# Layer 3 of a four-layer stack by double pairs of heads, with two query banks, two score banks and weight loads by halves

### What does this kernel compute?

```python
def _cross_attention(q_in, kv_in, wq, bq, wk, bk, wv, bv, wo, bo, bias_k, bias_v):
    b, q_len, _ = q_in.shape
    t = kv_in.shape[1]
    qh = (q_in @ wq + bq).reshape(b, q_len, H, K)
    kh = (kv_in @ wk + bk).reshape(b, t, H, K)
    vh = (kv_in @ wv + bv).reshape(b, t, H, K)
    kh = jnp.concatenate([kh, jnp.broadcast_to(bias_k, (b, 1, H, K))], axis=1)
    vh = jnp.concatenate([vh, jnp.broadcast_to(bias_v, (b, 1, H, K))], axis=1)
    scale = jnp.sqrt(jnp.asarray(K, q_in.dtype))
    logits = jnp.einsum('bqhk,bthk->bhqt', qh, kh) / scale
    weights = jax.nn.softmax(logits, axis=-1)
    ctx = jnp.einsum('bhqt,bthk->bqhk', weights, vh).reshape(b, q_len, H * K)
    return ctx @ wo + bo

def _forward(x, xf_1, xf_2, ...):
    res = x
    h = _layer_norm(x, ln1_scale, ln1_offset)
    x = res + _cross_attention(h, xf_1, wq1, bq1, wk1, ...)
    res = x
    h = _layer_norm(x, ln2_scale, ln2_offset)
    x = res + _cross_attention(h, xf_2, wq2, bq2, wk2, ...)
    h = _layer_norm(x, ln_mlp_scale, ln_mlp_offset)
    h = jax.nn.gelu(h @ w_fc1 + b_fc1, approximate=False) @ w_fc2 + b_fc2
    return x + h
```

### What does the change do?

In layer 3, two pairs are a double. VectorE sums, inverts and multiplies the softmax weights of two pairs in one instruction each (a tile of 128 x 520 and one of 128 x 512 in place of two of 128 x 260 and 128 x 256). TensorE turns four blocks in one step, ScalarE copies them with one instruction (128 x 512), and TensorE mixes a double in one step. The buffers of exponentials, weights and turned weights hold the same bytes; what held two pairs in turn now holds one double. Scores and queries have two banks of PSUM each, the second shared with the keys and the values, so those wait for the last scores and queries of the attention before. Each weight block of 512 KB is loaded as two halves with a semaphore each, in the order of the new string LOADS. The strings that order the steps are new for all four engines, in the layers before layer 3 as well.

```diff
@@ -83,18 +83,20 @@
     "tensor":
-        "aaaaakaaaaakkaaaaeararikrkkrerkkrreerekrkkrkrkskskkfhkfkhkkfkkhkffhfhhfkhfhbbkkkkkkkkkkkkkbkkbkkbkbb"
-        "bkfhkkkkkkfkhfhkkkkkkkfkhfhkkkkfkkhkkkqkkqlkqlpqvlpovlqpovlqpovlqpovlpqvolpvopkvookkkkkfkkhkkkqkqlql"
-        "pqvloplvqpovlqpovpqlvqlpolvpovopvoolfhlllllllllllll",
+        "aaaaakaaaaakkaaaaarkkrarikrekkrerreerkkrkkrkrkskskkfkhfkkhkfkkheffhfhhfkhfhbbkkkkkkkbkkkkkkbkkkbkbbb"
+        "kfkhkkkkkfkkhfhkkkkkkkfkhfkkhkkkfkkkhkkkkqqqllqqllpqvllqpoovqpollvopovokookkkkfkkkkhkkkqqlqlqqllpqvl"
+        "qpollvoqpolvopovooolfhlllllllllllll",
     "scalar":
-        "aaaaaakaaaeieaiskeekassskkfhkefhfhefhwwkxwkbxkbxbbbwxbwkwfxhkwxfhwxfhxkkfhwxwqwqlqxplvwpqlvxwqlpxvwp"
-        "lqvxwkqlpvpxlqvxplvwwpxvxxwkfhwxwqxqwlqplvqwlpwxvqplxvlwpqxvpwqlkqvlpxvpwlvxpxvxfhwllll",
+        "aaaakaaaaakesiaiekakssskefkehfhefewhfhwkwxbxkbxbkbbbwxxwkwfhkxfhxkwfwhwkfxhxwkqwqwqwlxlqqwpllqwvvllp"
+        "xxqvvpqxllvvwxpxvwvxxwkfwhxwqwkqwqxllqwqpwllqvvqxlwplxvvqlxpxlvvpwxvxvxwfhxllll",
     "vector":
-        "aaaaeaaaaeaarrrrrrrkrrrrrkrrrrarsksfhkffhkhffhfhhfhkbbkbbkbbbkfhfhfkhfhkfhkfhfhklllplpvlplvpvlpklvpv"
-        "lpvlpvvlfhfhkllpllpvlplvplvpvklplvplvpvvlfhfhllll",
+        "aaaaeaaaaaearrrrrkrrrrrrrkrrrrarkssfkhfkfhhffhfhhfhkbbbkbbkbbfhkfhfkhfhkfhfkfhhklklllpllpllvpvvvllpv"
+        "vvvlffhkhlklllpllplvvlplvvlpvvvvlfhfhllll",
     "gpsimd":
-        "akkedaaarrrrrrerrrsswexwxxwwxwbbwxwxxwllxwxwwxwxwxwxwxxwwxxllwxwxwxwwwxxwxwxxwllxwx",
+        "akkedaaarrrrrrrrresswewxxxwwwbbxwxxwwlxlwxwxwwwwwxxxxxwxwxxlwlwxwwwxwwxwxxxxxwllwxx",
 }
+
+LOADS = "0101010101010100010101010101110101000101010101011101010101"
@@ -205,7 +207,7 @@
         ge = end.take(FT, T)
-        r3 = sb("r3", [P, 2, 3, 2 * J])
+        r3 = sb("r3", [P, 3, 2, 2 * J])
         raw = sb("raw", [P, RAW_RING, WP])
@@ -297,7 +299,7 @@
         PRODUCTS = A1
-        QB, SB3, TB, OB, CB, F1B = A0, A1, R0, R1, B0, (A0, A1)
+        QB, SB3, TB, OB, CB, F1B = (A0, VB3), (A1, KB), R0, R1, B0, (A0, A1)
@@ -316,7 +318,12 @@
-        mixed_values = ps[:, CB:CB + 2, 0:T].rearrange("p t (hd q) -> p t hd q", hd=2)
+        mixed_values = [ps[:, CB:CB + 2, i * T:(i + 1) * T].rearrange("p t (hd q) -> p t hd q", hd=2) for i in range(2)]
+
+
+        def keys_before(m):
+
+            return LATE_PAIR if m < PAIRS else ALL_PAIRS
@@ -324,7 +331,7 @@
         vb_in = [sem(f"value_biases_loaded_{i}") for i in range(VB_RING)]
-        raw_in = [sem(f"raw_weights_loaded_{i}") for i in range(RAW_RING)]
+        raw_in = [[sem(f"raw_weights_loaded_{half}_{i}") for i in range(RAW_RING)] for half in range(2)]
@@ -410,13 +417,13 @@
-            def load_unit(n):
+            def load_half(n, half):
...
                 if n >= RAW_RING:
-                    sp.wait_ge(s["lo_made_0"], n - RAW_RING + 1)
-                    sp.wait_ge(s["lo_made_1"], n - RAW_RING + 1)
-                load(raw_in[n % RAW_RING], (raw[:, n % RAW_RING], {"kv": kvw, "qo": qow, "fc1": fc1, "fc2": fc2}[kind][m]))
+                    sp.wait_ge(s[f"lo_made_{half}"], n - RAW_RING + 1)
+                part = {"kv": kvw, "qo": qow, "fc1": fc1, "fc2": fc2}[kind][m][:, half * WP // 2:(half + 1) * WP // 2]
+                load(raw_in[half][n % RAW_RING], (raw_half(n, half), part))
@@ -442,14 +449,19 @@
-            for n, (kind, m) in enumerate(UNITS):
-                if n == RAW_RING:
+            next_unit = [0, 0]
+            for half in map(int, LOADS):
+                n = next_unit[half]
+                next_unit[half] += 1
+                if n == RAW_RING and half == 0:
                     for j in range(J):
...
                     load(brow_in, (brow[:], rows3.partition_broadcast(P)))
-                load_unit(n)
-                if kind == "kv":
+                load_half(n, half)
+                kind, m = UNITS[n]
+                if kind == "kv" and half == 1:
                     load_vrow(m)
+            assert next_unit == [len(UNITS)] * 2
             for j in range(J):
@@ -680,7 +692,7 @@
                     if t >= 1:
-                        pe.wait_ge(s["pT_read"], t * PAIRS)
+                        pe.wait_ge(s["pT_read"], t * PAIRS // 2)
                         pe.wait_ge(s["rest_added"], t)
@@ -795,6 +807,8 @@
                             pe.wait_ge(s["k_read"], m)
+                            if m == LATE_PAIR:
+                                pe.wait_ge(s["less_made"], PAIRS)
                             if m == SPLIT_PAIR:
@@ -812,6 +826,8 @@
                             pe.wait_ge(s["v_read"], m)
+                            if m == LATE_PAIR:
+                                pe.wait_ge(s["q_read"], PAIRS)
                         if n == 2:
@@ -823,16 +839,16 @@
                     pe.wait_ge(s["q_read"], m + 1)
-                    pe.wait_ge(s["k_read"], m + 1)
+                    pe.wait_ge(s["k_read"], keys_before(m) if m % 2 else m + 1)
                     if m == 0:
                         pe.wait_ge(s["kbias_made"], 1)
-                    if m >= 1:
-                        pe.wait_ge(s["less_made"], m)
+                    if m >= 2:
+                        pe.wait_ge(s["less_made"], m - 1)
                     for hd in range(2):
...
                                 at = (hd * J + t) * 2 * L
-                                last = mm(ps[h * L:(h + 1) * L, SB3, at:at + L + 1],
+                                last = mm(ps[h * L:(h + 1) * L, SB3[m % 2], at:at + L + 1],
                                           qT[:, m % 2, hd, (2 * t + h) * L:(2 * t + h + 1) * L], kT3[:, 2 * m + hd, 2 * h + t, :])
@@ -842,6 +858,7 @@
                 pe.wait_ge(s["k_read"], ALL_PAIRS)
+                pe.wait_ge(s["less_made"], ALL_PAIRS)
                 for _ in range(IDLE_PRODUCTS):
@@ -873,7 +890,8 @@
                         n = UNITS.index(("fc2", i // 2))
-                        pe.wait_ge(raw_in[n % RAW_RING], 16 * (n // RAW_RING + 1))
+                        for half in range(2):
+                            pe.wait_ge(raw_in[half][n % RAW_RING], 16 * (n // RAW_RING + 1))
                         w = raw[:, n % RAW_RING, :].rearrange("p (f e) -> p f e", f=FT // 2)
@@ -890,8 +908,10 @@
                             pe.wait_ge(AH[j].sem, AH[j].at(f"h hi {m // PAIRS}"))
-                    if m >= 1:
-                        pe.wait_ge(s["q_read"], m)
+                    if m >= 2:
+                        pe.wait_ge(s["q_read"], m - 1)
+                    if m % 2:
+                        pe.wait_ge(s["v_read"], keys_before(m))
                     for n, (w, h) in enumerate(((hi, h_hi), (lo, h_hi), (hi, h_lo))):
@@ -899,36 +919,38 @@
                             for c in HALVES:
-                                last = mm(chan(QB)[:, hd, :], w[:, hd, c, :], h[:, c, :], n == 0 and c == 0 and hd == 0, n == 2 and c == C - 1,
+                                last = mm(chan(QB[m % 2])[:, hd, :], w[:, hd, c, :], h[:, c, :], n == 0 and c == 0 and hd == 0, n == 2 and c == C - 1,
                                           skip_group_check=True)
...
-                for m in range(ALL_PAIRS):
-                    yield f"turn {m}"
-                    pe.wait_ge(s["probs_made"], m + 1)
-                    if m >= 1:
-                        pe.wait_ge(s["pT_read"], m)
-                    for hd in range(2):
-                        last = pe.transpose(ps[:, TB, hd * P:(hd + 1) * P],
-                                            probs3[:, m % 2, 2 * hd:2 * hd + 2, :].rearrange("p t l -> p (t l)"), eye)
+                for d in range(ALL_PAIRS // 2):
+                    yield f"turn {d}"
+                    pe.wait_ge(s["probs_made"], d + 1)
+                    if d >= 1:
+                        pe.wait_ge(s["pT_read"], d)
+                    for i in range(2):
+                        for hd in range(2):
+                            last = pe.transpose(ps[:, TB, (2 * i + hd) * P:(2 * i + hd + 1) * P],
+                                                probs3[:, i, 2 * hd:2 * hd + 2, :].rearrange("p t l -> p (t l)"), eye)
                     last.then_inc(s["probs_turned"], 1)
...
-                for m in range(ALL_PAIRS):
-                    yield f"mix {m}"
-                    pe.wait_ge(s["pT_read"], m + 1)
-                    pe.wait_ge(s["v_read"], m + 1)
-                    if m >= 1:
-                        pe.wait_ge(s["ctx_lo_made"], m)
-                    for hd in range(2):
-                        for h in range(2):
-                            for t in range(J):
-                                rows = slice(t * L, (t + 1) * L)
-                                for o in (slice(0, L), slice(L, 2 * L)):
-                                    last = mm(mixed_values[o, t, hd, h * L:(h + 1) * L], v3[rows, h, 2 * m + hd, o], pT[rows, m % 2, hd, h, :])
+                for d in range(ALL_PAIRS // 2):
+                    yield f"mix {d}"
+                    pe.wait_ge(s["pT_read"], d + 1)
```

(62 more changed lines are left out.)

### What did one profiled run look like?

How to read it: one execution, slowest core, us unless ns; L and a number is a source line. 1 busy time by engine, 2 the same in 40 slices (tenths; PEclk the granted TensorE clock), 3 DMA queues, 4 the chain that set the end, 5 groups by cost and what they waited for, 6 DMA issues and landing times.

```text
span 220.0 us, 5550 instructions; the slowest of 8 cores (218.5 to 220.0 us)
## 1 busy us (share of the span) xinstructions
PE 207.9 (94%) x2147; PEld 178.5 (81%) x2147; DVE 131.3 (60%) x299; ACT 122.3 (56%) x278; POOL 100.6 (46%) x95
## 2 busy tenths in 40 slices
PE   7799999999999999999999999999979999997995
PEld 6467776878888898888788899989877999886994
DVE  2549289774797597468535667575517666855400
ACT  2411615346142459459595687686765767763830
POOL 3334264750100468674565464539691745243600
PEclk9999999999999999999999999999999999999999
DMA  4993955514548535815232323463453052140201
GB/s 114 268 300 92 308 214 150 112 10 114 119 106 242 206 112 128 201 42 194 95 95 98 98 87 108 121 145 104 164 191 101 0 191 99 21 172 5 98 0 48
DMA packets 11194, 27.92 MB, mean 127 GB/s; under 512 B 2432, under 2 KB 5392, under 8 KB 10912
## 3 DMA queue, kind: packets, MB, share of 16 engines
q1 hardware_dynamic: 11024, 27.04, 42.1%
q0 software_dynamic: 144, 0.52, 0.8%
HBM read 27.28 MB, written 0.28 MB: 125 GB/s over the span
## 4 chain that ended last, share of the span: by engine, by line
PE 65%; DVE 12%; ACT 9%; DMA 5%; issue 4%; DVEq 2%; POOL 1%; SPq 0%; ACTq 0%
PE ps L461 60%; DMA second_area<-in_ctx 3%; DVE first_area L1311 2%; PE ps L914 2%; ACT v_hi L1093 2%; DMA raw<-in_qow 2%; ACT probs L1079 2%; ACT second_area L1093 2%; ACT spread L1203 1%; PE ps L471 1%; DVEq L1306 1%; DVE v_lo L1487 1%; ACT second_area L1183 1%; DVE c_lo L1540 1%; DVE st L1242 1%
## 5 line engine op out<-in xcount | busy, mean ns | idle before, releaser
L1632 POOL TENSOR_TENSOR w_lo<-raw,w_hi 128x512 fp32r<-128x512 f32 x54 | 70.9, 1331 | 58.0 <-ACT w_hi L1217 55.6
L1217 ACT CAST w_hi<-raw 128x512 fp32r<-128x512 f32 x54 | 32.3, 628 | 6.4 <-PE ps L461 3.4
L461 PE MATMUL ps<-first_area 128*128 128x256 f32 (+5 forms) x108 | 21.3, 370 | 0.8 <-DVE first_area L1255 0.8
L1551 POOL TENSOR_TENSOR rs<-mv,minus_half 128x1 f32<-128x1 f32 x14 | 7.8, 559 | 28.8 <-DVE mv L1246 24.1
L461 PEld LDWEIGHTS ps<-first_area 128*128 128x128 f32 (+4 forms) x108 | 15.8, 184 | 5.3 <-issue 2.6
L1540 DVE SCALAR_TENSOR_TENSOR c_lo<-ps,consts_sb,spread 128x256 fp32r<-128x256 f32 x32 | 14.0, 479 | 9.7 <-ACT spread L1203 9.5
L1155 ACT COPY kT<-ps 128x512 f32<-128x512 f32 x16 | 9.4, 584 | 13.0 <-PE ps L461 13.0
L1183 ACT ACTIVATE second_area<-ps,consts_sb 128x256 f32<-128x256 f32 x32 | 13.4, 472 | 5.3 <-PE ps L461 5.3
L1203 ACT ACTIVATE spread<-ps,consts_sb 128x256 fp32r<-128x256 f32 x32 | 13.4, 473 | 5.2 <-PE ps L461 5.0
L461 PE MATMUL ps<-v_hi,w_hi 128*128 128x256 f32 x80 | 14.1, 297 | 1.0 <-ACT second_area L1183 1.0
L461 PE MATMUL ps<-ctxT,kv_ring 128*128 128x256 f32 x56 | 14.3, 387 | 0.0
(11 more groups left out here) (185 smaller groups left out, 462.5 us busy)
## 6 DMA issues: line engine op xcount, KB each, us to landing
raw<-in_qow SPq DMA_DIRECT2D x16, 512.0 KB, 3.8
raw<-in_kvw SPq DMA_DIRECT2D x9, 512.0 KB, 4.2
kv_ring<-in_kvw SPq DMA_DIRECT2D x7, 512.0 KB, 4.4
vb<-value_biases SPq DMA_DIRECT2D x16, 128.0 KB, 4.6
raw<-in_fc SPq DMA_DIRECT2D x4, 512.0 KB, 3.6
second_area<-in_sq SPq DMA_DIRECT2D x1, 1024.0 KB, 11.5
first_area<-in_sq SPq DMA_DIRECT2D x1, 1024.0 KB, 13.5
consts_sb<-in_consts SPq DMA_DIRECT2D x1, 834.0 KB, 7.5
```

Of the source, the lines that this page charges most:

```text
L461: return pe.matmul(out, lhsT, rhs, start=start, stop=stop, **kw)
L1217: act.copy(w_hi[half][:, n % SPLIT_RING], raw_half(n, half)).then_inc(s[f"hi_made_{half}"], 1)
L1551: gp.tensor_tensor(rs[:, n, j:j + 1], mv[:, n, j, 1:2], minus_half[:, 0:1], ALU.pow).then_inc(rs_made[n][j], 1)
L1632: gp.tensor_tensor(w_lo[half][:, n % SPLIT_RING], raw_half(n, half), w_hi[half][:, n % SPLIT_RING].bitcast(F32), ALU.subtract)\
```

### How long did it take before?

| | |
|---|---|
| time, median of 3 runs | 223.88 us |
| time of the profiled execution | 221.82 us |
| span of its slowest core | 220.0 us |
| spans of the eight cores | 218.5 to 220.0 us |
| granted clock, all cores | 1.000 |
| TensorE busy | 207.9 us (94%) |
| VectorE busy | 131.3 us (60%) |
| ScalarE busy | 122.3 us (56%) |
| GpSimd busy | 100.6 us (46%) |
| TensorE's share of the chain that ended last | 65% |

### What was expected?

The prediction took TensorE to bound the kernel where the change acts. From 223.88 us it took 2.0 us of idle time won and added 0.6 us of lateness: 222.5 us, range 219.8 to 225.0.

### What happened to the run time?

Change in run time: -1.3%.

The changed kernel takes 221.01 us (median of 4 runs, 220.0 to 221.73) against 224.08 us (median of 4 of the kernel before, 223.88 without its one run of 397.22 us); the ratio is 0.9868 with a 95% interval of 0.9824 to 0.9912, so 2.0 to 3.9 us are gone. The profiled execution took 220.0 us, with spans from 215.4 to 218.2 us; before it took 221.82 us, with spans from 218.5 to 220.0 us. (The ratio compares fast runs and leaves out that of 397.22 us and two of the changed kernel, 221.32 and 220.70 us, in which four of the eight cores had a lower clock, about 0.977, and longer spans.)

The account below looks back on a forecast made before the run.

Parts of the forecast that it names:

- TensorE bounds layer 3: Where the change acts, TensorE was taken as the limit: busy 8.71 to 9.54 us in each 10 us.
- The number and the shape of the matmuls stay, so the change can win only idle time of TensorE: Layer 3's matmuls were taken as unchanged, leaving only 2.92 us of TensorE idle time in four stretches to win.
- Two thirds of TensorE's idle time won, 2.0 us: In layer 3, second query and score banks and sooner half loads were to win 2.0 of 2.92 us idle.
- the four windows of 10 us that the forecast used: Profile stretches from 140 to 170 and 190 to 200 us, with TensorE idle 0.46, 0.60, 1.29 and 0.57 us.
- A double of pairs comes 1.22 us later than a pair did; other products cover it inside the loop, and 0.6 us of it shows at the end: Sum, multiplication and copy (422, 425, 371 ns) grow with their tiles; half the lateness shows after the second attention, 0.6 us.
- VectorE isn't the limit, so merging its instructions is worth nothing by itself: In layer 3, VectorE, busy about 6 us in each 10, saves fixed costs by doubles, but this wins no time.

### Why was the prediction right in time and wrong in its source?

**The time.** The forecast was 222.5 us, 1.4 us less than before, with a range of 219.8 to 225.0. Measured were 221.01 us, about 3 us less than the kernel before beside it. Time and direction held; the gain is twice the forecast. That the time fell into the range is in part luck: the idle time that was to be won wasn't, and the source of the gain wasn't in the forecast.

**TensorE bounds layer 3: right.** It is busy for 94% of the span before and after.

**The number and the shape of the matmuls stay, so the change can win only idle time of TensorE: this is the step that failed.** The number is the same (2147), but busy time isn't fixed by it. Each change between products on the full 128 by 128 array and small matmuls (scores 128 by 64, mixes 64 by 64) costs TensorE time that the profile calls busy, and so does a change from scores to mixes or back. The main cause of the gain is that in the two attentions there are 31 such crossings in place of 54: the intervals at them take 8.18 us in place of 13.76, and after the intervals that became ordinary ones are counted (57.74 in place of 55.99 us, with four products moved elsewhere) crossings account for 3.4 us less in a stretch of 91.7 us. A pair of runs shows their price: 14 products added to the changed kernel cost 4.0 us more where they split groups of small matmuls (224.14 us) than where they stood among other products (220.12 us).

**Two thirds of TensorE's idle time won, 2.0 us: wrong.** The waits for emptied banks and for turned weights did fall by about 3.0 us, but others rose by 3.7 us; in sum they went from 6.90 to 7.78 us. In the four windows of 10 us that the forecast used, the idle time rose from 2.92 to 3.91 us, in part because a wait ahead of the MLP moved into the last of them.

**A double of pairs comes 1.22 us later than a pair did; other products cover it inside the loop, and 0.6 us of it shows at the end: only the direction held.** The three doubled instructions grew by 842 ns, not by 1.22 us, since each has a fixed part (422 to 695 ns for the sum of twice as many elements). But the lateness isn't covered inside the loop: TensorE waits 2.17 us for low parts of mixed values (0.10 before) and 3.52 us before turns (1.87 before). At the end of the second attention (its last 17 us) TensorE's waits of over 0.25 us are 1.84 us (median of the cores) in place of 0.53, so 1.3 us came on top and not 0.6. This new wait eats what the banks gave.

**VectorE isn't the limit, so merging its instructions is worth nothing by itself: wrong in this order of work.** With the sums, inverses and multiplications of a double done by pair again in the changed kernel, it took 226.07 us, 1.0185 of before in place of 0.9868. VectorE is busy only 60% of the span (4.4 to 6.5 us in each of the four windows of before, not about 6 in all), but in the doubled order TensorE waits for just this chain (14.20 us of waits in the two attentions in place of 7.78). About 60% of the added VectorE time is fixed parts; the rest is multiplications that stood still behind GpSimd, which the forecast didn't count.

**What the other parts are worth.** Half loads alone, put on the kernel before, changed nothing (221.74 us, 0.9990 of before). Taking away the second query bank or the second score bank gave 1.0203 and 1.0190 of before (226.86 and 226.10 us). The doubles, the banks and the order are one design: each bank and the merged instructions are needed so that the larger groups don't stall, and the larger groups are what pays.

**What stays open.** Layer 3 starts 0.48 us earlier; the new order ahead of it wasn't run by itself. On three of the eight cores a late half of a weight block made TensorE wait, and the two attentions took 1.1 to 2.7 us longer there than on the others; why these halves landed late, and whether whole loads would do better in the new order, no run shows.

### What carries over to other kernels?

On a kernel bound by TensorE, don't take its busy time as fixed by the matmuls: read the starts in the timeline and count how often full-size products and 64-wide matmuls change places, at about 0.3 us for each small group set among big products (208 + 149 + 220 ns for three intervals in place of some 118 + 20 + 118, at a clock of 1.000). Put small matmuls of one tile shape together, and pay for it with banks enough that the second member of the group needs no emptying. Then look for the engine chain that grew with the group, since its lateness shows as a new wait, whatever its engine's busy share says. Look at every core, and not only at the median: here the slowest core gained less than the others.

### What did the runs show of the hardware?

- A change of tile shape costs as much between two small kinds: a score group begins 149 ns after the last mix matmul starts, while inside groups the mean interval is 15 ns (mixes) and 31 ns (scores). Turns (128 by 128, 128 columns) among big products cost nothing: the first and the second big product behind a turn come after 28 and 203 ns, 231 ns for two intervals, against twice 118.
- In the kernel before, the weight load of a matmul starts 115 ns (median) ahead of it between big products, 56 or 57 ns ahead inside groups of small ones, and 2 ns ahead where the tile shape changes.
- VectorE's multiplication of two SBUF tiles waits for GpSimd's subtraction when it begins during it: 128 x 256 takes 990 to 1390 ns in place of 420 to 430 with the sums by pair, and 128 x 512 takes 1340 to 1360 in place of 690 (8 of 64 in the changed kernel). Whenever it began, it ended 0.28 us (128 x 256) or 0.55 us (128 x 512) after GpSimd's instruction. The traces agree with the Trainium skill, page "GPSIMD Engine Reference", section Specifications, which lists contention on the shared SBUF interfaces with VectorE instructions that have two SBUF inputs. The other way round, 16 multiplications of the changed kernel that were already running when GpSimd's instruction began kept their 692 to 694 ns, and the subtraction ended 1.13 to 1.15 us after the multiplication, so up to 1.61 us after its own start in place of 1.29.
- In the profiled execution after, the cores of die 0 (0 to 3) had a mean granted clock of 0.983 (median) and 217.5 us, those of die 1 1.000 and 216.6 us; before, all had 1.000, and the two kernels with added products had at least 0.999. The lower clock hid some of the gain: from the first product of the MLP to the end, cores 0 to 2 (0.977 to 0.988) took 16.25 to 16.58 us, and those at 1.000 took 15.90 to 15.96.
